# ScalarE's order at the chunks' seams, and the place of the third batch's gate work, in a slot-attention and mixture-of-experts kernel

## The edit

On ScalarE the gelu becomes a helper. At the end of a chunk ScalarE now rounds the last tile, makes the next chunk's first gelu, and then waits for the turned routing weights and copies them; before, it waited and copied ahead of the rounding. The accumulator's copy moves from ahead of the gelu of tile 4 to behind the gelu of tile 3, ahead of the rounding of tile 2. In the first chunk VectorE makes the third batch's `difference`, `scaled_difference`, `new_slots` and `residual` at tiles 8, 10, 14 and 17 in place of 3, 5, 8 and 14, and TensorE transposes that batch behind tile 14 in place of 10.

```diff
@@ ScalarE
             def weight_rows(b):
+                if b > 1:
+                    act.wait_ge(cw_stored, 16 * (b - 1))
                 if b:
-                    if b > 1:
-                        act.wait_ge(cw_stored, 16 * (b - 1))
                     nc.scalar.activation(cw_rows[:], MID[0:3 * E, :], ACT.Copy).then_inc(cw_copied, 1)
...
+            def gelu(c, f):
+
+                act.wait_ge(up_done, NF * c + f + 1)
+                held = c > 0 and not FH <= f < 2 * FH
+                nc.scalar.activation(up_bank(c, f)[:] if held else g[:, f % GR, :], up_bank(c, f)[:],
+                                     ACT.Gelu).then_inc(gelu_done, 1)
...
-                    if f == LAG and static != 0:
-                        copy_y(c - 1)
...
-                    act.wait_ge(up_done, NF * c + f + 1)
-                    held = c > 0 and not FH <= f < 2 * FH
-                    nc.scalar.activation(up_bank(c, f)[:] if held else g[:, f % GR, :], up_bank(c, f)[:],
-                                         ACT.Gelu).then_inc(gelu_done, 1)
+                    if f or static == 0:
+                        gelu(c, f)
+                    if f == GR and static != 0:
+                        copy_y(c - 1)
                     if f:
                         if f == 1 or f == 2:
                             act.wait_ge(gelu_done, NF * c + f)
                         hidden_high(c, f - 1, static != 0)
-                    if f == 17 and static != B - 1:
-                        act.wait_ge(cw_turned, c + 2)
-                        weight_rows(c + 1)
                 hidden_high(c, NF - 1, static != 0)
+                if static != B - 1:
+                    gelu(c + 1, 0)
+                    act.wait_ge(cw_turned, c + 2)
+                    weight_rows(c + 1)
@@ VectorE
-                    if f == 3:
+                    if f == 8:
                         dve.wait_ge(zd_ready, last - 1)
                         difference(last - 1, (last - 1) % B)
-                    if f == 5:
+                    if f == 10:
                         scaled_difference(last - 1, (last - 1) % B)
-                    if f == 8:
+                    if f == 14:
                         new_slots(last - 1, (last - 1) % B)
-                    if f == 14:
+                    if f == 17:
                         residual(2)
@@ TensorE
-                    if f == 10 and static == 0:
+                    if f == 14 and static == 0:
                         turn_h(2)
```

## The computation

```python
def _L0_xattn_ref(slots, P, ...):
    for _ in range(3):
        ...                                   # q, scores, softmax over slots, updates
        slots = gru_cell(updates, slots, ...) # (1 - z) * n + z * h
    return slots

def _L0_ffn_ref(x, Wg, Wu, Wd, W1, W2):       # T = 2048 tokens, E = 8, F = 256
    probs = softmax(xt @ Wg)
    topv, topi = jax.lax.top_k(probs, 2)      # weights of the two, normalised: cw
    h = gelu(einsum('td,edf->tef', xt, Wu))
    y = einsum('tef,efd->ted', h, Wd)
    moe = einsum('ted,te->td', y, cw)
    return gelu(xt @ W1) @ W2 + moe

x = x + _L0_xattn_ref(layernorm(x), ctx, ...)
x = x + _L0_ffn_ref(layernorm(x), ...)
```

## Baseline

| what | value |
| --- | --- |
| time, median of 3 runs | 226.58 us (226.42 to 226.59) |
| span of the profiled execution | 225.9 us |
| TensorE (PE) busy | 209.9 us, 93% |
| VectorE (DVE) busy | 187.2 us, 83% |
| ScalarE (ACT) busy | 173.5 us, 77% |
| GpSimd (POOL) busy | 110.7 us, 49% |

### One profiled run, no edit

The page is one execution under the profiler, slowest core; times in us unless marked ns, Lnnn a source line. Parts: engine busy times, 40 slices in busy tenths (PEclk is TensorE's granted clock), DMA queues, the critical chain, the costliest instruction groups (busy, mean ns, idle before and its releaser), DMA issues.

```text
span 225.9 us, 3383 instructions
## 1 busy us (share of the span) xinstructions
PE 209.9 (93%) x1032; PEld 163.5 (72%) x1032; DVE 187.2 (83%) x436; ACT 173.5 (77%) x387; POOL 110.7 (49%) x112
## 2 busy tenths in 40 slices
PE   6699799999999999999979899899998999989993
PEld 4456587788887887767758686777885888758882
DVE  3759777998999899998999995989979979686562
ACT  2565989999999997968659658768668698588881
POOL 6664445665756565010265640667614576136750
PEclk9889999999999999999999999999999999999999
DMA  6801230222211000000000002710008200083001
GB/s 155 227 0 21 78 104 0 58 61 58 60 50 25 2 12 12 15 12 0 0 1 0 3 0 73 256 49 0 0 4 285 90 0 0 3 258 118 0 0 46
DMA packets 13650, 12.05 MB, mean 53 GB/s; under 512 B 1209, under 2 KB 10537, under 8 KB 13633
## 3 DMA queue, kind: packets, MB, share of 16 engines
q1 hardware_dynamic: 12928, 11.51, 17.2%
q10 hardware_dynamic: 704, 0.33, 0.7%
HBM read 9.76 MB, written 1.10 MB: 48 GB/s over the span
## 4 chain that ended last, share of the span: by engine, by line
PE 60%; DVE 14%; ACT 13%; issue 8%; DMA 2%; POOL 2%; SPq 0%; DVEq 0%; ACTq 0%; POOLq 0%
PE bank L1103 8%; PE bank L1105 8%; PE bank L1104 8%; PE bank L1109 6%; PE bank L1110 5%; PE bank L1359 5%; PE bank L1164 4%; PE bank L1140 3%; PE bank L1157 3%; DVE work L1075 3%; PE bank L1158 3%; DMA ctx_tok<-in_ctx_dram 2%; ACT work L663 2%; ACT g_hi L638 2%; PE bank L1178 1%
## 5 line engine op out<-in xcount | busy, mean ns | idle before, releaser
L424 POOL TENSOR_TENSOR g_lo<-work,g_hi 128x512 fp32r<-128x512 f32 x40 | 52.1, 1308 | 65.6 <-ACT g_hi L638 65.2
L638 ACT ACTIVATE g_hi<-work 128x512 fp32r<-128x512 f32 x66 | 41.4, 627 | 16.2 <-DVE work L1081 9.8
L1081 DVE TENSOR_TENSOR work<-bank,w_ffn 128x512 f32<-128x512 f32 x42 | 28.6, 685 | 9.0 <-ACT bank L663 8.7
L663 ACT ACTIVATE bank<-bank 128x512 f32<-128x512 f32 x48 | 27.7, 580 | 5.7 <-PE bank L1105 5.7
L1109 PE MATMUL bank<-g_hi,w_lo 128*128 128x512 f32 x72 | 28.6, 397 | 2.3 <-ACT work L642 2.3
L1359 PE MATMUL bank<-g_lo,w_hi 128*128 128x512 f32 x72 | 28.4, 394 | 0.4 <-DVE g_lo L992 0.4
L1103 PE MATMUL bank<-in_lo,w_hi 128*128 128x512 f32 x68 | 28.2, 414 | 0.3 <-DVE g_lo L992 0.2
L1110 PE MATMUL bank<-g_hi,w_hi 128*128 128x512 f32 x72 | 28.1, 391 | 0.0
L1105 PE MATMUL bank<-in_hi,w_hi 128*128 128x512 f32 x68 | 26.6, 392 | 0.0
L1104 PE MATMUL bank<-in_hi,w_lo 128*128 128x512 f32 x68 | 26.6, 391 | 0.0
L992 DVE TENSOR_TENSOR g_lo<-work,g_hi 128x512 fp32r<-128x512 f32 x26 | 17.8, 684 | 5.5 <-ACT g_hi L638 5.1
(11 more groups left out here) (171 smaller groups left out, 536.3 us busy)
## 6 DMA issues: line engine op xcount, KB each, us to landing
w_ffn<-cw_dram SPq DMA_DIRECT2D x21, 256.0 KB, 5.0
x_tok<-in_x_dram SPq DMA_DIRECT2D x4, 256.0 KB, 3.7
w_ffn<-in_L_ffn_Wd_dram SPq DMA_DIRECT2D x4, 256.0 KB, 3.0
w_ffn<-in_L_ffn_Wu_dram SPq DMA_DIRECT2D x3, 256.0 KB, 2.8
g_lo<-g_hi SPq DMA_DIRECT2D x12, 64.0 KB, 2.0
out_dram<-h_t SPq DMA_DIRECT2D x3, 256.0 KB, 2.3
w_ffn<-in_L_ffn_W_dram SPq DMA_DIRECT2D x2, 128.0 KB, 2.7
w_ffn<-in_L_ffn_Wu_dram SPq DMA_DIRECT2D x2, 128.0 KB, 2.7
```

What stands on the lines that cost most here:

```text
L424: nc.gpsimd.tensor_tensor(g_lo[:, f % HLR, :], gc[:, f % GR, :], g_hi[:, f % HLR, :].bitcast(fp32), ALU.subtract).then_inc(g_lo_ready, 1)
L638: nc.scalar.activation(g_hi[:, f % HLR, :], src, ACT.Copy).then_inc(g_hi_ready, 1)
L663: nc.scalar.activation(up_bank(c, f)[:] if held else g[:, f % GR, :], up_bank(c, f)[:], ACT.Gelu).then_inc(gelu_done, 1)
L1081: nc.vector.tensor_tensor(gc[:, f % GR, :], up_bank(c, f)[:], cw_all[:, e, :], ALU.mult).then_inc(scaled, 1)
```

## A guess before measuring

TensorE, nearly always busy through the expert stage, was taken as the bound, its loss counted in its own waits. 226.58 less 2.7 us (three seams) and 1.5 us (first chunk) gave 222.4 us, range 221.2 to 224.4.

## Timing with the edit

Run time went down by 1.5%.

The kernel takes 223.49 us (median of 4 runs, 222.79 to 224.15) against 226.59 us before (226.42 to 226.77): a recorded ratio of 0.9849, with a 95% interval of 0.9811 to 0.9887 (the two medians alone give 0.9863). The profiled execution took 223.84 us with a span of 221.8 us.

The account below looks back on a forecast made before the run.

Parts of the forecast that it names:

- The seams' mechanism: Three seams: ScalarE idles 1.61 us for turned weights; 1.1 us of work fits there, and the accumulator's copy passes a 0.6 us rounding.
- The seams' size: TensorE at the three seams: 0.9 us won at each, 2.7 us in all, limited to its wait and the stall before.
- The first chunk's sum: First chunk: TensorE's waits for a scaled tile and the routing's last sum, 1.5 us together, counted as won.
- wait for a scaled tile: First chunk: TensorE's 0.8 us wait, to go when VectorE's difference and scaled difference come later, freeing 1.3 us.
- the routing sum: First chunk: TensorE's 0.7 us wait for the routing's last sum, to go as the later transpose no longer stops for it.
- The way to a slower time: Late first chunk: postponed VectorE work delays the last rounding, TensorE waits for weights; 227.2 us, chance 0.05 for slower by over 0.2%.

## Looking back

### Why the prediction was right, and which of its steps were not

The forecast was 222.4 us, and 223.49 us was measured, faster and inside its range. In the trace the part of the kernel that the change touches, from TensorE's first transposes of routing weights to its last transposes of the output, became 4.08 us shorter, against 4.2 us forecast. The medians differ by 3.1 us; they mix executions whose first 100 us, the same in both kernels, differ by over one us, and the difference between 3.1 and 4.08 us was not taken apart run by run.

**What decided the outcome.** ScalarE's order at the three seams, where one chunk of tokens passes into the next, is the larger cause: put in alone, it made the stretch from the first turned routing weights to the last transposes 2.45 us shorter (116.20 to 113.75 us). The third batch's later gate work alone (VectorE's three operations, the residual and the transpose at later tiles of the first chunk) made it 1.64 us shorter, and the two add up to 4.09 us, where the whole change has 4.08.

**The seams' mechanism held.** The forecast said that ScalarE idles 1.61 us for the turned weights while a rounding and a gelu stand behind that wait, and that TensorE then waits for the accumulator's copy. The last tile had been scaled at 134.61 us, 1.7 us before ScalarE left its wait at 136.29 us. The Trainium skill, on the page "PSUM — Partial Sum Buffer", section "Engine vs sequencer instructions", calls ScalarE's queue strictly first in, first out; the trace agrees, with that 1.61 us of idling ahead of work that was ready. With the weights' wait ahead of the rounding again, each seam took 0.86 us longer; with the accumulator's copy back behind one more rounding, 0.5 us longer.

**The seams' size did not.** The forecast took 0.9 us for each seam, 2.7 us in all, as TensorE's 0.8 us of wait for the accumulator's copy and a short stall before it. Each seam won 1.41 us on average, 4.24 us in all, because both stops cost more than the time recorded as idle. TensorE's matmuls there start 0.23 us apart when nothing stops them. At the first seam the short stall, for a low half that VectorE was making, put the next two starts 0.49 and 0.33 us apart, 0.36 us lost; the wait for the copy put them 1.18 and 0.33 us apart, 1.05 us lost. Together that is 1.41 us. Of the 4.24 us 1.9 us were given back, of which the forecast had nothing: in the second chunk TensorE waited 1.4 us for the norm instead of 0.5, at the second seam 0.3 us for the copied weights, since the gelu that now stands ahead of them held ScalarE until 164.67 us (their copy began 1.16 us after TensorE's transposes, 163.44 to 164.60 us, where it had been 0.64, 165.69 to 166.33 us), and in the third chunk 0.5 us went between the seam and the next weights. The net of 2.44 us (the whole change over the later gate work alone) is close to 2.7 us by luck: the two misses offset each other.

**The first chunk's sum was right for other waits than those named.** The forecast counted 0.8 us of wait for a scaled tile and 0.7 us for the routing sum as won, 1.5 us; the chunk became 1.76 us shorter. The wait for the routing sum went: the later transpose and residual alone are worth 0.86 us. The wait for a scaled tile did not: it is 0.8 us after as before. One postponed operation, the difference of 0.72 us, had stood ahead of that tile, and without it TensorE and the tile both came 0.6 us earlier, because the same operation had also made TensorE stop 0.4 us just before, for a low half. That wait went, and so did the 0.3 us for the first norm; in the whole VectorE's postponed work is worth 0.90 us. (The scaled difference, which the forecast took as 0.60 us from the chain of waits, lasts 0.68 us in the timeline.)

**The way to a slower time stayed away in the first chunk.** The forecast had named one: the postponed work piles up late in the first chunk, the last rounding comes late, and TensorE waits for the weights. The work did pile up at the chunk's end, but the last rounding was still done at 134.25 us, 0.3 us after TensorE began to turn the weights, and these were spread 1.84 us after they were turned, against 1.83 before.

**What gave the gain back.** Between the first seam and its norm the second chunk gave back 0.89 us, the largest part of the 1.9 us. The transfer that spreads the weights over the partitions starts with ScalarE's copy of their rows, so it gained less than the rest: at the first seam that copy starts 1.61 us earlier (136.29 to 134.68 us), while VectorE came to the first expert with transferred weights 2.63 us earlier (142.26 to 139.63 us), and waited 0.66 us for them. In a kernel that leaves this wait out, by multiplying that expert's tiles by a tile that lay ready, the norm came 0.40 us sooner after the transposed output (7.03 against 7.43 us) and the whole stretch was 0.52 us shorter. The other 0.49 us stays there. With the accumulator's copy put back alone, the output came 0.5 us later but the norm only 0.07 us later (11.94 us after the weights' spread, against 11.87), so 0.44 us of the 0.89 us is gain of the copy's place that VectorE's way to the norm does not get. That the two parts add up to the 0.89 us was not shown by taking both out at once. Over the whole stretch the copy put back made the three seams 1.5 us longer and the stretch only 0.72 us, so about half of what its new place wins at the seams is given back. How the rest of the 1.9 us comes about is read from the traces alone.

### What to carry to other kernels

On an engine that works in program order, look for an operation that is ready but stands behind a wait for something later; moving it into the idle time can pay on the chain that follows, also where it delays what was waited for by a little: here 1.1 us of work was moved, and each seam gained 0.86 us by it. When two waits stand in a row on the bottleneck and one operation upstream feeds both, removing that operation can take away the first and only shift the second, as here, so count them once. Price a stop from one start to the next, and not by the idle time alone. And ask of every gain at a seam what then comes next: a transfer that started with the old order is not moved up by as much as the engines are.

### What the runs showed of the hardware

An elementwise operation of VectorE took twice its time beside GpSimd. The new slots of 512 columns took 0.68 us at 105.83 us before the change, where GpSimd stood idle. The difference took 0.72 us in its old place, where GpSimd's operation ended 0.17 us after it began, and 1.48 us in its new place, where it began 0.38 us into GpSimd's low half; GpSimd's line ends at 119.96 us and VectorE's 0.56 us after it. (After the change, first chunk, GpSimd's timeline.)

```profile
118.66 1.30 POOL L424 TENSOR_TENSOR g_lo<-work,g_hi 128x512 fp32r<-128x512 f32 x1 [1.94 <-ACT g_hi L638]
...
129.26 1.61 POOL L424 TENSOR_TENSOR g_lo<-work,g_hi 128x512 fp32r<-128x512 f32 x1 [1.85 <-ACT g_hi L638]
```

The new slots, which began at 129.03 us just ahead of GpSimd, took 0.69 us, and GpSimd's operation 1.61 instead of 1.30 us: in these rows the one that begins second is delayed. The Trainium skill, "SBUF — State Buffer", section "SBUF: two separate sides", states this as an exclusive lock on a port pair that the two engines share, taken by a VectorE operation with two SBUF inputs or a GpSimd operation for its whole length. These two rows agree on who is delayed. One row does not fit the whole length: before the change the scaled difference, which has two SBUF inputs too, began at 115.20 us inside GpSimd's operation on 128x4 elements (114.77 to 115.78 us, a span that is rough on this engine) and took 0.68 us, no longer than beside an idle GpSimd. The postponed difference thus cost VectorE 0.76 us more than before, and the new slots, moved out of such a meeting, 0.78 us less (1.47 to 0.69 us).

TensorE's granted clock early in the kernel differs between executions. The stretch 10 to 30 us (us, then busy time of PE, PEld, DVE, ACT, POOL, then the granted clock, the transfers' share and GB/s), first of the kernel after the change, then of the one with the later gate work alone, whose programs are the same up to there:

```profile
10.00:30.00 20.00, 17.97 (x86) 11.80 (x86) 14.71 (x55) 14.24 (x30) 10.29 (x17) 0.93 0.17 49
```

```profile
10.00:30.00 20.00, 17.48 (x90) 12.26 (x91) 15.87 (x59) 15.39 (x32) 10.28 (x17) 1.00 0.19 51
```

A mean of 0.93 is a part of the stretch at the lower of the clock's two levels, 1.2 GHz, and the rest at 2.4 GHz. The first weights of the experts were turned at 106.01 us in the one and at 104.83 us in the other. Over 10 to 40 us two of the eight traces here have a granted clock of 1.00, with this mark at 104.83 and 104.89 us, and six have a mean of 0.94 or 0.95, with the mark at 105.97 to 106.28 us. The 1.2 us between the two kernels shown were made by no part of the change. They are over a quarter of what the change is worth, and they are why small differences here are better read from mark to mark than from whole times.
